# A batched attention kernel on one core: slice-token matmuls by head pairs, one 8-row bias matmul, odd heads on partitions 64 to 127

**Trace summary.** How to read it: one execution, slowest core, us unless ns; L and a number is a source line. 1 busy time by engine, 2 the same in 40 slices (tenths; PEclk the granted TensorE clock), 3 DMA queues, 4 the chain that set the end, 5 groups by cost and what they waited for, 6 DMA issues and landing times.

```text
span 467.2 us, 8529 instructions
## 1 busy us (share of the span) xinstructions
PE 323.0 (69%) x2799; PEld 240.7 (52%) x2799; DVE 345.8 (74%) x1435; ACT 181.0 (39%) x377; POOL 284.0 (61%) x312
## 2 busy tenths in 40 slices
PE   2288459967957698779967895989588845551452
PEld 2146346644646466556755674667465634541351
DVE  0637321266668987999899989878999889999950
ACT  1003124313434445455435634454456244542240
POOL 4670223357765877487758766866687768846410
PEclk9998575567667965887688678557886766655666
DMA  6110000000000000110000000100010100000011
GB/s 128 38 40 1 0 0 2 1 0 1 2 0 2 11 1 2 18 18 2 4 14 17 0 11 6 17 0 8 9 17 0 18 8 11 6 13 11 14 29 23
DMA packets 25331, 5.88 MB, mean 13 GB/s; under 512 B 19413, under 2 KB 24790, under 8 KB 25304
## 3 DMA queue, kind: packets, MB, share of 16 engines
q1 hardware_dynamic: 23958, 4.10, 5.1%
q0 software_dynamic: 512, 1.05, 1.0%
q10 hardware_dynamic: 834, 0.40, 0.3%
HBM read 3.44 MB, written 2.10 MB: 12 GB/s over the span
## 4 chain that ended last, share of the span: by engine, by line
DVE 44%; PE 29%; POOL 11%; issue 8%; ACT 4%; DMA 2%; DVEq 0%; POOLq 0%; ACTq 0%
DVE ohw L687 7%; DVE best L595 4%; PE pQ L962 4%; DVE best L590 3%; DVE key L744 3%; DVE win L724 3%; PE pC L865 3%; PE pC L864 3%; PE pS L968 2%; DVE win L622 2%; POOL keym L380 2%; PE pT L977 2%; POOL q_rs L363 2%; DVE ohlb L684 2%; DVE q_t L641 2%
## 5 line engine op out<-in xcount | busy, mean ns | idle before, releaser
L917 PE MATMUL pT<-ohl,ohw 128*32 128x64 f32 x1024 | 49.8, 375 | 37.5 <-DVE ohw L687 20.6
L380 POOL TENSOR_TENSOR keym<-key,keylt 128x1024 f32<-128x1024 f32 x16 | 44.6, 2790 | 36.5 <-DVE keylt L599 36.5
L917 PEld LDWEIGHTS pT<-ohl,ohw 128*32 128x32 f32 x1024 | 44.4, 180 | 42.4 <-DVE ohw L687 39.3
L367 POOL TENSOR_TENSOR q_rn<-q_ss,mhalf_c 128x16 f32<-128x16 f32 x16 | 46.9, 2934 | 12.0 <-DVE q_ss L643 12.0
L363 POOL TENSOR_TENSOR q_rs<-q_ss,mhalf_c 128x8 f32<-128x8 f32 x16 | 33.3, 2079 | 17.4 <-DVE q_ss L637 17.4
L687 DVE SCALAR_TENSOR_TENSOR ohw<-t 128x128 f32<-128x128 f32 x128 | 43.6, 409 | 0.0
L385 POOL TENSOR_TENSOR q<-q_r,b_sb 128x512 f32<-128x512 f32 x16 | 20.5, 1279 | 32.7 <-DVE q_r L703 32.7
L595 DVE MAX8 best<-keym 128x8 f32<-128x64 f32 x256 | 36.7, 214 | 1.9 <-POOL keym L380 1.9
L1051 ACT ACTIVATE ohl<-ohlb 128x2048 f32<-128x2048 bf16 x16 | 30.5, 1904 | 15.2 <-DVE ohlb L684 15.2
L1008 PE MATMUL pS<-kb,q_nT 64*128 64x128 f32 x256 | 27.1, 373 | 12.0 <-DVE q_r L703 9.1
L590 DVE MAX8 best<-key 128x8 f32<-128x64 f32 x256 | 33.9, 209 | 0.0
(11 more groups left out here) (186 smaller groups left out, 815.4 us busy)
## 6 DMA issues: line engine op xcount, KB each, us to landing
scratch<-sct SPq DMA_DIRECT2D x64, 16.0 KB, 1.9
wacc<-scratch SPq DMA_DIRECT2D x16, 64.0 KB, 1.8
out_dram<-res SPq DMA_DIRECT2D x16, 64.0 KB, 1.6
wqT_sb<-ffn_wqT_dram ACTq DMA_DIRECT2D x1, 256.0 KB
wx_sb<-wx_dram SPq DMA_DIRECT2D x1, 256.0 KB
h_all<-tok_dram,ids_sb POOLq DMA_INDIRECT x16, 2.7
wout_sb<-woutT_dram SPq DMA_DIRECT2D x1, 256.0 KB
wfxT_sb<-wfxT_dram SPq DMA_DIRECT2D x1, 256.0 KB
```

Of the source, the lines that this page charges most:

```text
L367: G.tensor_tensor(q_rn[:, :], q_ss2[:, :], mhalf_c[:, :], ALU.pow).then_inc(F["rn"], 1)
L380: G.tensor_tensor(keym[:, :, :], key[:, :, :], keylt[:, :, :], ALU.mult).then_inc(S["mask"], 1)
L917: last = T.matmul(pT[32 * j:32 * j + 32, c * GRP * LO:(c + 1) * GRP * LO], ohw[:, :, first:P:P // GRP], ohl[:, :, first:P:P // GRP].rearra ...
```

**Timings so far.**

- time, median of 3: 466.12 us (462.7 to 468.77)
- time of the profiled execution: 469.05 us
- its span: 467.2 us
- PE / PEld busy: 323.0 us (69%) / 240.7 us (52%)
- DVE busy: 345.8 us (74%)
- ACT busy: 181.0 us (39%)
- POOL busy: 284.0 us (61%)
- chain that ended last: DVE 44%, PE 29%, POOL 11%, issue 8%, ACT 4%, DMA 2%
- mean granted TensorE clock: 0.721
- L864, records of the slice-token matmul: 128, 21.3 us busy
- L865, records of its bias matmul: 128, 21.5 us busy

**Reference program.**

```python
h = take(weight, tensor)                       # tokens, 128 wide
fx_mid = (x @ Wfx.T + bfx).reshape(B, N, H, DH)
slice_weights = softmax(slice_logits)          # per token and head, over 32 slices
slice_norm = slice_weights.sum(axis=2)
slice_token = einsum('bhnd,bhnm->bhmd', fx_mid, slice_weights) / (slice_norm + 1e-5)
q, k, v = slice_token @ Wq.T, slice_token @ Wk.T, slice_token @ Wv.T
attn = softmax(einsum('bhmd,bhkd->bhmk', q, k) * scale)
out_slice = einsum('bhmk,bhkd->bhmd', attn, v)
out_x = einsum('bhmd,bhnm->bhnd', out_slice, slice_weights)
h = h + out_x @ Wout.T + bout
# then a product-key expert layer: layernorm, queries, two top-16 searches of 64
# keys per head, the top 16 of their sums, softmax, weighted expert mix, residual
```

**Change tried.**

`att_st` issues one bias matmul over all heads and then one matmul for each pair of heads, 5 in place of 16. The bias matmul needs the sums of weights as 8 rows, each zero outside its own head's columns: VectorE writes them to `a_nb` with one more operation per batch and a constant mask `head_c`, and `att_snT` transposes those. Each pair result fills 128 partitions, of which the upper 64 are right for the odd head and the lower 64 for the even one. `mqk` and `vw` are kept on both halves accordingly, and the matmuls that read `a_stT` take each head from its half.

```diff
@@ -87,7 +87,8 @@
         wfxT_sb = sb("wfxT_sb", [D, INNER])
         wsT_sb = sb("wsT_sb", [DH, M])
         bxT_sb = sb("bxT_sb", [DH, H])
-        bfx_sb = sb("bfx_sb", [1, INNER])
+        bfx_sb = sb("bfx_sb", [H, 2, DH])
+        head_c = sb("head_c", [P, CH, H])
         bsl_sb = sb("bsl_sb", [1, M])
         aq_sb = sb("aq_sb", [DH, DH])
         ak_sb = sb("ak_sb", [DH, DH])
@@ -96,8 +97,8 @@
         temp_sb = sb("temp_sb", [P, H])
         rtemp = sb("rtemp", [P, H])
         lw = sb("lw", [D, HM])
-        mqk = sb("mqk", [DH, DH])
-        vw = sb("vw", [DH, H, D])
+        mqk = sb("mqk", [P, DH])
+        vw = sb("vw", [P, H // 2, D])
         wqT_sb = sb("wqT_sb", [D, H, DH])
         bq_sb = sb("bq_sb", [1, H, DH])
         g_sb = sb("g_sb", [P, DH])
@@ -134,9 +135,10 @@
         a_rden = sb("a_rden", [P, CH])
         a_sn = sb("a_sn", [P, CH, D + 1])
         a_snT = sb("a_snT", [P, HM])
-        a_nnT = sb("a_nnT", [1, HM])
-        a_stT = sb("a_stT", [DH, HM])
-        a_uT = sb("a_uT", [DH, HM])
+        a_nb = sb("a_nb", [P, CH, H])
+        a_nnT = sb("a_nnT", [H, HM])
+        a_stT = sb("a_stT", [P, HM])
+        a_uT = sb("a_uT", [P, HM // 2])
         a_sv = sb("a_sv", [P, CH, D])
         a_smx = sb("a_smx", [P, CH])
         a_se = sb("a_se", [P, CH, M])
@@ -206,10 +208,10 @@
         logit_loads = sem("logit_loads"); query_loads = sem("query_loads"); other_loads = sem("other_loads")
         ids_in = sem("ids_in"); gathered0 = sem("gathered0"); gathered = sem("gathered")
         pc = sem("pc"); setup_v = sem("setup_v"); setup_p = sem("setup_p"); setup_t = sem("setup_t")
-        setup_a = sem("setup_a"); setup_b = sem("setup_b"); setup_o = sem("setup_o")
+        setup_a = sem("setup_a"); setup_b = sem("setup_b"); setup_o = sem("setup_o"); setup_h = sem("setup_h")
         A = {n: sem("a_" + n + "_done") for n in (
             "st", "mv", "t", "rs", "x", "xTp", "xT", "lg", "mx", "sub", "exp", "sum", "rsum", "sw", "s", "swTp", "swT",
-            "den", "rden", "sn", "snTp", "snT", "stp", "stT", "up", "uT", "scp", "smx", "ssub", "sexp", "ssum",
+            "den", "rden", "sn", "nb", "snTp", "snT", "stp", "stT", "up", "uT", "scp", "smx", "ssub", "sexp", "ssum",
             "srs", "at", "atT", "pp", "p", "op", "h2")}
         F = {n: sem("f_" + n + "_done") for n in (
             "st", "mv", "t", "rs", "x2", "x2Tp", "x2T", "qc", "q", "inner", "ssp", "sq", "gate", "ss", "t2", "rq", "qr", "q1",
@@ -232,7 +234,8 @@
             (k_raw[:, 0, :], keys0), (k_raw[:, 1, :], keys1), (b_sb[:, :], ln_b.partition_broadcast(P)),
             (aq_sb[:, :], attn_wq), (ak_sb[:, :], attn_wk), (av_sb[:, :], attn_wv)]
         OTHER_LOADS = [
-            (wout_sb[:, :, :], woutT.rearrange("(h i) o -> i h o", i=DH)), (wfxT_sb[:, :], wfxT), (bfx_sb[:, :], bfx),
+            (wout_sb[:, :, :], woutT.rearrange("(h i) o -> i h o", i=DH)), (wfxT_sb[:, :], wfxT), (bfx_sb[:, 0, :], bfx.rearrange("p (h d) -> (p h) d", d=DH)),
+            (bfx_sb[:, 1, :], bfx.rearrange("p (h d) -> (p h) d", d=DH)),
             (downT_sb[:, :], downT), (up_sb[:, :], up[0:E, :])]
 
 
@@ -447,6 +450,7 @@
             bqg = rows[:, BQG:BQG + INNER].rearrange("p (h d) -> p h d", d=DH)
             brow = rows[:, BLG:BLG + HM].rearrange("p (h m) -> p h m", m=M)
 
+            V.memset(head_c[:, :, :], 0.0).then_inc(setup_h, 1)
             V.memset(ones[:, :], 1.0).then_inc(setup_o, 1)
             V.memset(pick[:, :], 0.0)
             V.memset(parts[:, :], 0.0)
@@ -454,6 +458,10 @@
             for h in range(2):
                 V.memset(half_c[h * DH:(h + 1) * DH, h:h + 1], 1.0 / DH)
                 V.memset(half_c[h * DH:(h + 1) * DH, 1 - h:2 - h], 0.0)
+            dv.wait_ge(setup_h, 1)
+            for h in range(H):
+                c, j = divmod(h, HPC)
+                V.memset(head_c[32 * j:32 * j + 32, c, h:h + 1], 1.0)
             V.memset(one_bias[:, :], ONE)
             V.memset(exp_bias[:, :], -float(TOP >> IDX) / UNIT)
             for k in range(TPB):
@@ -555,6 +563,9 @@
                 dv.wait_ge(A["rden"], b + 1)
                 V.tensor_tensor(a_sn[:, :, :], sl, a_rden[:, :].unsqueeze(2).broadcast_to([P, CH, D + 1]),
                                 ALU.mult).then_inc(A["sn"], 1)
+                dv.wait_ge(A["sn"], b + 1)
+                V.tensor_tensor(a_nb[:, :, :], a_sn[:, :, D:D + 1].broadcast_to([P, CH, H]), head_c[:, :, :],
+                                ALU.mult).then_inc(A["nb"], 1)
 
             scp = pA[:, 256:256 + CH * M].rearrange("p (c m) -> p c m", m=M)
 
@@ -811,11 +822,11 @@
             def weights():
                 pe.wait_ge(query_loads, 16 * len(QUERY_LOADS))
                 pe.wait_ge(other_loads, 16 * len(OTHER_LOADS))
-                T.matmul(pQ[0:DH, P:P + DH], aq_sb[:, :], ak_sb[:, :], start=True, stop=True)
+                for n in range(2):
+                    T.matmul(pQ[64 * n:64 * n + 64, P:P + DH], aq_sb[:, :], ak_sb[:, :], start=True, stop=True)
                 T.transpose(pQ[:, 0:PK], k_unit[:, :, :, :].rearrange("p r s d -> p (r s d)"), ident[0:PK, 0:PK])
                 for n in range(2):
-                    T.matmul(pS[0:DH, 512 * n:512 * n + 512], av_sb[:, :], wout_sb[:, 4 * n:4 * n + 4, :],
-                             start=True, stop=True)
+                    T.matmul(pS[64 * n:64 * n + 64, 0:512], av_sb[:, :], wout_sb[:, n:H:2, :], start=True, stop=True)
                 for c in range(4):
                     last = T.matmul(pM[:, c:c + 1], bqc_row[:, c * P:(c + 1) * P], ones[0:1, 0:1],
                                     start=True, stop=True)
@@ -852,28 +863,36 @@
                 pe.wait_ge(A["sn"], b + 1)
                 for c in range(CH):
                     T.transpose(pA[:, c * P:(c + 1) * P], a_sn[:, c, 0:D], ident[:, :])
-                    last = T.matmul(pA[0:1, 256 + c * P:256 + (c + 1) * P], a_sn[:, c, D:D + 1], ident[:, :],
+                pe.wait_ge(A["nb"], b + 1)
+                for c in range(CH):
+                    last = T.matmul(pA[0:H, 256 + c * P:256 + (c + 1) * P], a_nb[:, c, :], ident[:, :],
                                     start=True, stop=True)
                 last.then_inc(A["snTp"], 1)
 
             def att_st(b):
                 pe.wait_ge(setup_v, 6)
                 pe.wait_ge(A["snT"], b + 1)
-                for h in range(H):
-                    o = pC[0:DH, h * M:(h + 1) * M]
-                    T.matmul(o, wfxT_sb[:, h * DH:(h + 1) * DH], a_snT[:, h * M:(h + 1) * M], start=True, stop=False)
-                    last = T.matmul(o, bfx_sb[0:1, h * DH:(h + 1) * DH], a_nnT[0:1, h * M:(h + 1) * M],
-                                    start=False, stop=True)
+                T.matmul(pC[:, 0:HM], bfx_sb[:, :, :].rearrange("h n d -> h (n d)"), a_nnT[:, :],
+                         start=True, stop=False)
+                for n in range(H // 2):
+                    last = T.matmul(pC[:, n * 2 * M:(n + 1) * 2 * M], wfxT_sb[:, n * P:(n + 1) * P],
+                                    a_snT[:, n * 2 * M:(n + 1) * 2 * M], start=False, stop=(n == H // 2 - 1))
                 last.then_inc(A["stp"], 1)
+
+            def own_head(n):
+                return a_stT[64 * n:64 * n + 64, :].rearrange("p (c s m) -> p c s m", s=2, m=M)[:, :, n, :]
 
             def att_uv(b):
                 pe.wait_ge(setup_v, 6)
                 pe.wait_ge(A["stT"], b + 1)
-                T.matmul(pC[0:DH, 256:512], mqk[:, :], a_stT[:, :], start=True, stop=True)
+                for n in range(2):
+                    T.matmul(pC[64 * n:64 * n + 64, 256:384], mqk[64 * n:64 * n + 64, :], own_head(n),
+                             start=True, stop=True)
                 for h in range(H):
                     c, j = divmod(h, HPC)
-                    last = T.matmul(pA[32 * j:32 * j + 32, c * D:(c + 1) * D], a_stT[:, h * M:(h + 1) * M],
-                                    vw[:, h, :], start=True, stop=True)
+                    n = 64 * (h % 2)
+                    last = T.matmul(pA[32 * j:32 * j + 32, c * D:(c + 1) * D], a_stT[n:n + 64, h * M:(h + 1) * M],
+                                    vw[n:n + 64, h // 2, :], start=True, stop=True)
                 last.then_inc(A["up"], 1)
 
             def att_scores(b):
@@ -881,8 +900,10 @@
                 pe.wait_ge(A["uT"], b + 1)
                 for h in range(H):
                     c, j = divmod(h, HPC)
+                    n = 64 * (h % 2)
                     last = T.matmul(pA[32 * j:32 * j + 32, 256 + c * M:256 + (c + 1) * M],
-                                    a_uT[:, h * M:(h + 1) * M], a_stT[:, h * M:(h + 1) * M], start=True, stop=True)
+                                    a_uT[n:n + 64, (h // 2) * M:(h // 2 + 1) * M], a_stT[n:n + 64, h * M:(h + 1) * M],
+                                    start=True, stop=True)
                 last.then_inc(A["scp"], 1)
 
             def att_mix(b):
@@ -1055,11 +1076,10 @@
 
             def weights():
```

(11 more changed lines are left out.)

**Forecast.** TensorE and serial attention bound the first batches, with VectorE close behind or ahead in the middle ones; about 13 us from the shorter path and 1.8 from `weights()`, against 2 for the added operation, gave 453 us, range 446 to 461.

**After the run.** The kernel now needs 2.8% less time.

The changed kernel takes 453.18 us (median of 10 runs, 451.98 to 454.3); the kernel before, run beside it, 469.72 us (10 runs, 462.7 to 473.39). The ratio is 0.9715, 95% interval 0.9678 to 0.9752: faster by 2.8%. All ratios here are taken over fast runs alone (of one kernel, those within 1.5% of its fastest), which leaves out half of the ten runs before, so this one lies nearer to 1 than the quotient of the medians, 0.965. In the profiled executions the span fell from 467.2 to 452.1 us.

What follows compares the result with a forecast made beforehand.

Steps and rivals of the forecast that it cites:

- the path and the cap: Slice sums to scores: path about 2.8 us shorter per batch, counting only as far as VectorE idles before the softmax maximum.
- The sum, 13 us less, 453 us: Whole kernel: shorter path and `weights()` saving, less the added VectorE operation, give 13 us less, 453 us.
- with `weights()`: In `weights()`, two matmuls of 3.60 us in all write different halves and may overlap, 1.8 us less on the chain.
- VectorE's idle time caps the gain: Before the softmax maximum: idle 6.00, 3.28, 1.96, 0 and 2.82 us in batches two, three, four, six and seven limits gains.
- Five matmuls at 0.28 us and a bias of up to 1.08 us, 2.2 us in all: Slice-token product, second batch: four matmuls at about 0.28 us plus the bias, about 2.2 us for 4.54, 2.3 less.
- The clock: Slice-token product: 0.28 us per matmul, read at mean granted clock 0.72 in the second batch, was kept for four new ones.
- mqk in halves, half of 1.08 us: The mqk matmul, split over the two halves of the array, should take half of its 1.08 us.
- The added VectorE operation, 2 us: One more small VectorE operation per batch with a wait, about 0.25 us each, costs 2 us over eight batches.
- Giving back later, 463 us: Rival: later GpSimd and VectorE waits return savings beyond the first two batches, about 463 us; within 2% had chance 0.26.

**Why the prediction was right.**

The main cause of the measured outcome: the slice-token product is on the path from the slice sums to the scores, and the change cut it from 3.74 to 4.81 us per batch to 1.73 us (1.83 in the last batch, 3.08 in the first). With the 16 matmuls alone put back, 64 wide as they had been, the kernel took 465.76 us, for 453.18 changed and 468.05 before beside it. The greater part of that cut was not the smaller number of matmuls but the end of the turns between matmuls over 128 rows and over 1 row. With the 16 kept and merely put into two groups, products and then biases, the kernel before went from 468.05 to 457.5 us. Of this cause the prediction had the path and the cap right, and the price of the matmuls near in size but not right in its reason.

- **The sum, 13 us less, 453 us.** Measured 453.18 us. The gain was 2.8% by the ratio (13 us on 466), 15.1 us between the two traces and 16.5 us between the medians, as the kernel before ran anywhere from 462.7 to 473.4 us. By the traces, the first three batches brought 11.1 us for the 10.2 forecast (with `weights()`), the fourth and seventh 4.8 for 4.8, and the other three lost 0.8, where 2 us were charged over all eight. So the forecast time was hit more closely than its terms were.
- **VectorE's idle time caps the gain.** The prediction read for five batches how long VectorE idled before the softmax maximum, and let a batch gain no more; it took the fifth and the eighth to be like the sixth, with no idle time, and so they were. This was the step that carried the forecast. The fourth batch gained 1.98 us with 1.96 idle before, the seventh 2.83 with 2.82, the third 3.43 with 3.28, and the fifth, sixth and eighth, with none, lost 0.28, 0.42 and 0.06. With 16 matmuls, 128 wide, in place of the five in the first three batches only, the product took 17.9 us longer in all; 16.9 of them arrived at the third batch's residual add and 17.6 at the end. In those batches hardly anything hides the path.
- **Five matmuls at 0.28 us and a bias of up to 1.08 us, 2.2 us in all.** This term was mis-sized, by pricing matmuls by their number. They took 1.73 us, so 2.8 us were saved in the second batch for the 2.3 forecast, and the mechanism was another. That the size came out near is in part luck: by that price, the same 16 matmuls in another order would have brought nothing. Eleven products of the old shape, issued one behind the other, took 1.47 us, 0.117 each from start to start. By turns with a one-row bias they took 0.23 each at full clock. With the bias one head late, still by turns, the kernel stayed at 0.9985 of the one before (0.9946 to 1.0023); in two groups it was at 0.9815. The runs give the price, 0.115 us a turn at full clock, and not its reason. The Trainium skill states, in the page TensorEngine Tiling (Array Packing), Tiling Modes, Key Properties: "Changing tiling mode (not just tile) drains the TensorE". That would account for the price if a matmul over 128 rows and one over 1 row run in different modes, which no run here shows. The eight rows that the change uses do not matter for it: by turns with products of the same width they cost the same 3.74 us as one row.
- **The clock.** The prediction took 0.28 us from a stretch at 0.72 of full clock and held that mixed clock for the new matmuls. In the profile before, the clock fell from 2.4 to 1.2 GHz amid the 16 matmuls in five batches (0.23 us each, then 0.35), and those took 4.5 to 4.8 us, where the others took 3.74. After, six of the eight batches run the five at full clock, in 1.73 us; the last took 1.83 at a mean granted clock of 0.9, and the first 3.08. About 0.8 of the 2.8 us that the product saved in the second and third batch (4.54 less 3.74) is this, a part that the prediction did not name. It also left out that the matmuls behind would change clock: the mqk product and the matmuls with `vw` ran at 1.2 GHz in every batch before, 1.08 us each, and in the fourth, sixth and seventh batch after at 2.4 GHz, 0.43 and 0.64 us. In these batches it won nothing more, since VectorE capped the gain. As a rival, the mean clock over the whole run does not carry the result: with the 128-wide matmuls in the first three batches the profiled execution had a mean granted clock of 0.759, higher than the 0.753 of the changed kernel, and took 471.51 us. With eleven more matmuls per batch off the path the kernel took 453.34 us, but as their busy time was small that bounds the effect of the count and not that of the clock.
- **mqk in halves, half of 1.08 us.** It took 0.69 us at the same 1.2 GHz, in the second batch: 0.39 saved, for 0.54 forecast.
- **The added VectorE operation, 2 us.** Without it the kernel took 452.16 us, for 453.34 of the run beside it: 1.2 us, with overlapping ranges. It takes 0.18 us, for the 0.25 charged. Whether all batches pay for it or only those that VectorE paces, the runs don't show.
- **Giving back later, 463 us.** This did not happen. The lead of 13.1 us at the fourth batch was still 12.4 at the sixth, grew to 15.2 in the seventh, and was 15.1 at the end.

The errors of size went opposite ways. In the first batch the product saved only 1.45 us (4.53 less 3.08, at what its lengths say was the lower clock), and the batch gained 4.07 for the 4.6 forecast with `weights()`. The second and third gained 3.63 and 3.43 for 2.8 each: 2.8 from the product and 0.39 from mqk, while the last 0.4 and 0.2 us are not traced to a step.

**What to carry to other kernels.**

Where two engines are near a tie, read the idle time of the one that isn't being changed, batch by batch, at the point where the two meet: in the fourth and seventh batch here it was, to 0.02 us, what a shorter path could win. Before paring down the number of small matmuls, look at the distance from start to start of two neighbours: if matmuls over many rows alternate with matmuls over few, put like with like first. Here that reordering, a few lines and no new buffers, gave about 2% (a ratio of 0.9815, interval 0.9765 to 0.9864), two thirds of a change that also touched layouts, copies and a new VectorE operation.

**What the runs showed of the hardware.**

- A turn between a float32 matmul over 128 rows and one over 1 or 8 rows costs 0.115 us at full clock, about as much as the matmul itself (0.117 us from start to start, 64 wide, 32 columns). Shown for weights 64 wide: 16 matmuls took 3.74 us with 15 turns, 3.51 with 13 and 2.13 with one.
- With 128-wide weights the alternating matmuls took 0.33 us at full clock and 0.56 at half, for 0.23 and 0.35 with 64-wide ones, so weights wider than the result needs made them dearer. How much of this is the load and how much the turn wasn't tried.
- ScalarE now stands close behind on the path. In the fourth batch the five matmuls are done at 157.54 us, but ScalarE has a table load until 157.57 and `warm` behind it, and its copy to `a_stT` starts at 157.69. So an earlier end of the matmuls would hardly have started it sooner in that batch.
